# Starting a narrow attention inside the feed-forward ahead of it, and ending it inside the one behind it

**Trace summary.** The page is one execution under the profiler, slowest core; times in us unless marked ns, Lnnn a source line. Parts: engine busy times, 40 slices in busy tenths (PEclk is TensorE's granted clock), DMA queues, the critical chain, the costliest instruction groups (busy, mean ns, idle before and its releaser), DMA issues. The chain is left out here.

```text
span 576.5 us, 12144 instructions; the slowest of 8 cores (566.9 to 576.5 us)
## 1 busy us (share of the span) xinstructions
PE 506.6 (88%) x4964; PEld 404.0 (70%) x4964; DVE 417.7 (72%) x864; ACT 296.0 (51%) x491; POOL 196.0 (34%) x148
## 2 busy tenths in 40 slices
PE   4797679999588798998899999798999987987997
PEld 4575569989467685456688877586687876765785
DVE  4689895674995655995876487677887779787663
ACT  3443253463486635943657554372567553535543
POOL 0244111425478602520132212143124313254553
PEclk9979889999867879896899999997999999999899
DMA  8500014000000000002000000401500000000000
GB/s 247 170 1 1 1 29 142 2 1 1 1 0 2 2 2 0 0 2 79 5 2 3 2 2 1 128 1 59 180 2 2 1 3 2 2 1 1 1 18 18
DMA packets 6932, 16.10 MB, mean 28 GB/s; under 512 B 1823, under 2 KB 3295, under 8 KB 6622
## 3 DMA queue, kind: packets, MB, share of 16 engines
q1 hardware_dynamic: 6878, 15.34, 8.9%
HBM read 14.81 MB, written 0.52 MB: 27 GB/s over the span
## 5 line engine op out<-in xcount | busy, mean ns | idle before, releaser
L1096 POOL TENSOR_TENSOR probL<-probL,invL 128x1024 f32<-128x1024 f32 x16 | 30.4, 1902 | 140.5 <-DVE invL L1391 140.5
L2187 POOL TENSOR_TENSOR h_loM<-hM,h_hiM 126x512 fp32r<-126x512 f32 x28 | 36.3, 1299 | 44.6 <-ACT h_hiM L2312 44.5
L1338 ACT ACTIVATE projL<-bank 128x512 f32<-128x512 f32 x64 | 38.0, 598 | 23.3 <-PE bank L354 11.2
L1497 POOL TENSOR_TENSOR k_masked<-k_stack,ahead_second 96x512 fp32r<-96x512 f32 x29 | 33.2, 1173 | 14.0 <-DVE k_stack L1779 13.9
L1997 ACT ACTIVATE hM<-bank,ahead_scales 128x512 f32<-128x512 f32 x36 | 23.1, 685 | 27.0 <-PE bank L354 27.0
L1944 PEld LDWEIGHTS bank<-w2T,hM 128*128 128x128 f32 x288 | 34.5, 191 | 3.4 <-ACT hM L1997 1.4
L1232 PE MATMUL bank<-probTL,valuesL 64*64 64x64 f32 x1024 | 36.7, 222 | 0.2
L1232 PEld LDWEIGHTS bank<-probTL,valuesL 64*64 64x64 f32 x1024 | 32.9, 134 | 5.3 <-issue 1.1
L1944 PE MATMUL bank<-w2T,hM 128*128 128x128 f32 x288 | 35.2, 276 | 1.0 <-ACT hM L1997 1.0
L1926 POOL TENSOR_TENSOR accM<-accM,partM 128x512 f32<-128x512 f32 x16 | 20.7, 1294 | 36.1 <-DVE partM L2018 35.8
L1267 ACT ACTIVATE headT_hiL<-bank 128x512 fp32r<-128x512 f32 x32 | 17.4, 596 | 28.5 <-PE bank L1232 28.5
(11 more groups left out here) (315 smaller groups left out, 1535.2 us busy)
## 6 DMA issues: line engine op xcount, KB each, us to landing
ahead_second<-in_L0w SPq DMA_DIRECT2D x2, 1152.0 KB, 13.2
ahead_second<-in_L3gate SPq DMA_DIRECT2D x1, 882.0 KB
ahead_second<-in_L3up SPq DMA_DIRECT2D x1, 882.0 KB
ahead_second<-in_L3down SPq DMA_DIRECT2D x1, 882.0 KB
ahead_second<-in_L3owner SPq DMA_DIRECT2D x1, 661.5 KB
x<-in_x SPq DMA_DIRECT2D x2, 256.0 KB, 5.8
wqL<-in_L0wq SPq DMA_DIRECT2D x1, 512.0 KB, 4.5
woL<-in_L0wo SPq DMA_DIRECT2D x1, 512.0 KB, 8.0
```

The lines of the kernel that those rows point to most:

```text
L1096: nc.gpsimd.tensor_tensor(segments(prob[:, n % 2, :]), segments(prob[:, n % 2, :]), per_segment(inv[:, n % 2, :]), ALU.mult).then_inc(*pro ...
L1338: nc.scalar.activation(proj[:, u, :], bank[f"P{u}"][:, :], ACT.Copy, scale=scale if u % 2 == 0 else 1.0).then_inc(*P_kept.add())
L1497: engine.tensor_tensor(k_masked[:, n % 4, :, h, :], segments(k_stack[:, n % 2, :].bitcast(F32)), band_mask[0:ROWS, h:h + 1].unsqueeze(2).t ...
L2187: nc.gpsimd.tensor_tensor(h_lo[:, a % SLOTS, :], h[:, a % 3, :], h_hi[:, a % SLOTS, :].bitcast(F32), ALU.subtract).then_inc(*lo_ready.add())
```

**Starting point.**

- time, median of 3: 573.61 us (573.01 to 584.38)
- the profiled execution: 578.08 us, span 576.5 us on core 7
- spans of the 8 cores: 566.9 to 576.5 us
- busy TensorE (matmul), VectorE, ScalarE, GpSimd: 88%, 72%, 51%, 34% of the span
- ternary experts end (last expert output on TensorE): at about 141 us
- narrow attention ends (last output projection): at about 219 us
- first projection of the wide attention that follows the piecewise stage: at 261.84 us

**Reference program.**

```python
x = x + _L0_ffn_ref(_layernorm(x, axis=-1), ...)             # ternary mixture: all 8 experts and a shared one
x = x + _L1_xattn_ref(_layernorm(x, axis=-1), ctx_768, ...)  # narrow attention
x = x + _L1_ffn_ref(_layernorm(x, axis=-1), ...)             # piecewise-linear GELU

def _L1_xattn_ref(x, y, Wq, bq, Wk, bk, Wv, bv, Wo, bo):
    ...
    q = _split_heads(x @ Wq + bq)
    k = _split_heads(y @ Wk + bk)
    v = _split_heads(y @ Wv + bv)
    scores = jnp.einsum('bhqd,bhkd->bhqk', q, k) * scale
    weights = jax.nn.softmax(scores, axis=-1)
    out = jnp.einsum('bhqk,bhkd->bhqd', weights, v)
    ...
    return out @ Wo + bo
```

**Modification.** The first part of the narrow attention becomes a class, `NarrowHead`. Its weights are split, its values projected, its keys of bands 0 and 1 projected, stacked and masked at fixed steps of the ternary stage, in PSUM banks 2 and 3; the queries of bands 0 and 1 and the first softmax stand at that stage's end. Each projection is evicted once instead of twice: ScalarE makes the scaled low part, and VectorE adds it to the projection in its bank. There is one pair of score banks instead of two, and three slots instead of four for queries and masked keys. Of four masks of a band GpSimd does three and ScalarE one. The tokens' high and low parts are taken from the transpose's bank. The last band's transposes, output, normalisation and projection (`Rest`) are issued among the first group of the piecewise stage, whose banks differ for that, and whose two groups no longer overlap. The `keep_warm` calls in this stretch are gone.

```diff
+def keep_high_tokens(nc, act, c, bank, j, slot, xt_done, xT_ready):
+
+    act.wait_ge(*xt_done.at(j + 1))
+    nc.scalar.activation(c.xT_hi[slot][:, :], bank[:, :], ACT.Copy).then_inc(*xT_ready.add())
+
+
+def keep_low_tokens(nc, dve, c, bank, j, slot, xT_ready, xT_split):
+
+    dve.wait_ge(*xT_ready.at(j + 1))
+    nc.vector.tensor_tensor(c.xT_lo[slot][:, :], bank[:, :], c.xT_hi[slot][:, :].bitcast(F32), ALU.subtract)\
+        .then_inc(*xT_split.add(2))
 
...
+class NarrowHead:
+
+
+    LEAD = 2
...
+        self.q_stack = sb("q_stack", [ROWS, 3, 2 * G * 2 * SEQ], F32R)
+        self.k_masked = sb("k_masked", [ROWS, 3, 2 * G, 4, SEQ], F32R)
+        self.first_k_bank, self.first_v_bank = c.bank[2], c.bank[3]
+        self.k_bank, self.q_bank = c.bank[5], c.bank[4]
...
+        self.s_bank = c.psum[:, 2:4, :]
...
+    def bank_of_k(self, n):
+        return (self.first_k_bank if n < self.LEAD else self.k_bank)[0:self.ROWS, :]
+
+    def bank_of_q(self, n):
+        return (self.first_v_bank if n == 0 else self.first_k_bank if n == 1 else self.q_bank)[0:self.ROWS, :]
...
+    def keep_k(self, act, n):
+        act.wait_ge(*self.K_done.at(n + 1))
+        if n:
+            act.wait_ge(*self.k_stacked.at(n))
+        self.nc.scalar.activation(self.k_off[:, :], self.bank_of_k(n), ACT.Identity, scale=self.raw["low"][0:self.ROWS, 1:2],
+                                  bias=self.k_bias_off[:, n % self.Q:n % self.Q + 1]).then_inc(*self.k_kept.add())
...
+    def stack_k(self, dve, n):
+        dve.wait_ge(*self.k_kept.at(n + 1))
+        if n >= 2:
+            dve.wait_ge(*self.pool_masked.at(3 * (n - 1)))
+            dve.wait_ge(*self.act_masked.at(n - 1))
+        self.nc.vector.scalar_tensor_tensor(out=self.k_stack[:, n % 2, :], in0=self.bank_of_k(n),
+                                            scalar=self.raw["bk"][0:self.ROWS, n % self.Q:n % self.Q + 1],
+                                            in1=self.k_off[:, :].bitcast(F32), op0=ALU.add, op1=ALU.add)\
+            .then_inc(*self.k_stacked.add())
...
+    def mask_on_gpsimd(self, pool, n, h):
+        if h == 0:
+            pool.wait_ge(*self.k_stacked.at(n + 1))
+            if n >= 3:
+                pool.wait_ge(*self.S_done.at(n - 2))
+        keys = self.k_stack[:, n % 2, :].bitcast(F32).rearrange("p (s k) -> p s k", k=SEQ)
+        mask = self.raw["mask"][0:self.ROWS, h:h + 1].unsqueeze(2).to_broadcast([self.ROWS, 2 * G, SEQ])
+        self.nc.gpsimd.tensor_tensor(self.k_masked[:, n % 3, :, h, :], keys, mask, ALU.mult)\
+            .then_inc(*self.pool_masked.add())
+
+    def mask_on_scalar(self, act, n):
+        act.wait_ge(*self.k_stacked.at(n + 1))
+        if n >= 3:
+            act.wait_ge(*self.S_done.at(n - 2))
+        keys = self.k_stack[:, n % 2, :].bitcast(F32).rearrange("p (s k) -> p s k", k=SEQ)
+        self.nc.scalar.activation(self.k_masked[:, n % 3, :, 3, :], keys, ACT.Copy,
+                                  scale=self.raw["mask"][0:self.ROWS, 3:4]).then_inc(*self.act_masked.add())
...
+    def softmax(self, dve, n):
+        slot = n % 2
+        dve.wait_ge(*self.S_done.at(n + 1))
+        scores = self.s_bank.rearrange("p r c -> p (r c)").rearrange("p (s k) -> p s k", k=SEQ)
+        self.nc.vector.tensor_reduce(self.neg_max[:, slot, :], scores, axis=AX.X, op=ALU.max, negate=True)\
+            .then_inc(*self.max_ready.add())
+        dve.wait_ge(*self.max_ready.at(n + 1))
+        self.nc.vector.tensor_tensor(self.prob[:, slot, :].rearrange("p (s k) -> p s k", k=SEQ), scores,
+                                     self.neg_max[:, slot, :].unsqueeze(2).to_broadcast([P, 16, SEQ]), ALU.add)\
+            .then_inc(*self.S_read.add())
+
...
+    def prepare_on_gpsimd(self, pool, i, ex):
+        if i == 0 and ex == 5:
...
+                self.nc.gpsimd.memset(self.sample_and_zeros(slot)[:, :, 1, :].bitcast(F32), 0.0)\
+                    .then_inc(*self.zeros_set.add())
+            pool.wait_ge(*self.zeros_set.at(ex - 5))
+        if i == 1 and ex in (1, 2, 3):
+            self.mask_on_gpsimd(pool, 0, ex - 1)
+            pool.wait_ge(*self.pool_masked.at(ex))
+        if i == 1 and ex in (4, 5, 6):
+            self.mask_on_gpsimd(pool, 1, ex - 4)
+            pool.wait_ge(*self.pool_masked.at(ex))
...
+    def prepare_on_tensor(self, pe, step):
+        if step == 11:
+            pe.wait_ge(*self.c.ahead.narrow_in.at(16 * len(self.raw)))
+            self.nc.tensor.matmul(self.first_k_bank[:, 0:D], self.raw["bv"], self.raw["wo"], start=True, stop=True)\
+                .then_inc(*self.bias_done.add())
+            self.project_v(0)
+        if step == 15:
+            pe.wait_ge(*self.bias_ready.at(1))
+            self.project_k(pe, 0)
+        if step == 20:
+            pe.wait_ge(*self.v_kept.at(2))
+            self.project_v(1)
+        if step == 22:
+            pe.wait_ge(*self.k_stacked.at(1))
+            self.project_k(pe, 1)
+
+    def prepare_on_scalar(self, act, step):
+        if step == 9:
+            act.wait_ge(*self.c.ahead.narrow_in.at(16 * len(self.raw)))
+            for name, kept in (("wk", self.wk_hi), ("wq", self.wq_hi)):
+                self.nc.scalar.activation(kept[:, :], self.raw[name], ACT.Copy).then_inc(*self.high_kept.add())
+        if step == 16:
+            act.wait_ge(*self.bias_off.at(2))
+            self.keep_k(act, 0)
+        if step == 18:
+            self.keep_v(act, 0)
+        if step == 21:
+            self.mask_on_scalar(act, 0)
+        if step == 22:
+            self.keep_v(act, 1)
+        if step == 24:
+            self.keep_k(act, 1)
+        if step == 27:
+            self.mask_on_scalar(act, 1)
+
+    def prepare_on_vector(self, dve, step):
+        vector, raw, ROWS = self.nc.vector, self.raw, self.ROWS
+        if step == 12:
+            for m, (name, high, low) in enumerate((("wk", self.wk_hi, self.wk_lo), ("wq", self.wq_hi, self.wq_lo))):
+                dve.wait_ge(*self.high_kept.at(m + 1))
+                vector.tensor_tensor(low[:, :], raw[name], high[:, :].bitcast(F32), ALU.subtract)\
+                    .then_inc(*self.low_kept.add())
+        if step == 13:
+            for m, (name, off) in enumerate((("bq", self.q_bias_off), ("bk", self.k_bias_off))):
+                vector.tensor_scalar(off[:, :], raw[name][0:ROWS, :], raw["low"][0:ROWS, m:m + 1], None, ALU.mult)\
+                    .then_inc(*self.bias_off.add())
+            dve.wait_ge(*self.bias_done.at(1))
+            vector.tensor_tensor(self.bo_all[:, :], self.first_k_bank[:, 0:D], raw["bo"], ALU.add)\
+                .then_inc(*self.bias_ready.add())
+        if step == 19:
+            self.stack_k(dve, 0)
+        if step == 26:
+            self.stack_k(dve, 1)
...
+        def scores(n):
+            pe.wait_ge(*head.q_stacked.at(max(n + 1, LEAD)))
+            pe.wait_ge(*head.pool_masked.at(3 * (n + 1)))
+            pe.wait_ge(*head.act_masked.at(n + 1))
+            if n:
+                pe.wait_ge(*S_read.at(n))
...
+            last.then_inc(*S_done.add())
...
-        def turn_probs(n, half):
+            if n > LEAD:
+                pe.wait_ge(*head.q_stacked.at(n))
+            head.project_q(pe, n)
+
+        for m in range(NS):
+            if m >= 2:
+                turn_probs(pe, m - 2)
+            scores(m)
+            if m + LEAD < NS:
+                if m:
+                    pe.wait_ge(*head.k_stacked.at(m + LEAD))
+                head.project_k(pe, m + LEAD)
+            if q_after(m) and m != Q - 1:
+                project_q(q_after(m))
+            if m == NS - 2:
+                turn_output(pe, 0)
+            if m >= 2:
+                output(pe, m - 2)
+            if m == Q - 1:
+                pe.wait_ge(*head.q_stacked.at(Q))
+                transpose_group(nc, pe, c, xt_bank, 1, xh_ready, xt_done)
+                pe.wait_ge(*xT_split.at(4))
+                project_q(Q)
+            if m == NS - 2:
+                project_out(pe, 0)
+        turn_probs(pe, NS - 2)
+        output(pe, NS - 2)
+        pe.wait_ge(*head.q_stacked.at(NS))
+        transpose_group(nc, pe, c, xt_bank, NG, xh_ready, xt_done)
...
+    class Rest:
+
+
+        scores_read, done = S_read.at(NS), x_done.at(NG)
...
+            head.softmax(dve, n)
+
         for m in range(NS):
             if m == NS - 2:
-                normalise_output(0)
-            softmax(m)
-            if m + LEAD < NS:
-                stack_parts(m + LEAD)
-        add_output(0)
-        dve.wait_ge(*x_done.at(1))
-        scales.take(dve, 0)
-        normalise_group(nc, dve, c, NG, xh_ready, xt_done)
-        normalise_output(NG - 1)
-        add_output(NG - 1)
-
-    return Stage(nc, tensor, scalar, vector, gpsimd=gpsimd, sync=sync)
+                normalise_output(dve, 0)
+            if m == NS - 1:
+                add_output(dve, 0)
+                dve.wait_ge(*x_done.at(1))
+                scales.take(dve, 0)
+                normalise_group(nc, dve, c, NG, xh_ready, xt_done)
```

(197 more changed lines are left out.)

472 lines of the change are left out of this document (185 added, 287 removed).

**Effect.** Run time went down by 2.7%.

The changed kernel took 557.71 us (median of 4, 557.55 to 559.0), a ratio of 0.9733 to the kernel before, with a 95% interval of 0.9707 to 0.9759. The median of before over all its runs of that comparison reads 578.8 us because two of its four were disturbed; the ratio leaves those out, and the other two, 573.01 and 573.61 us, are what 557.71 is held against: 15.6 us less. The forecast was 548.

The account below looks back on a forecast made before the run. In-order engine chains were taken to bound the narrow attention and its borders, VectorE the piecewise stage. Start -6.5, bands -5, tail -10 and second stage about -4 sum to -25.5: 548 us, range 536 to 563.

Parts of the forecast that it names:

- The start: Before the first scores: keys, masks, values made in expert-stage slack remove 11 us, less about 4.5 of projections; -6.5 us.
- The term for the added work: Expert stage: the projections that TensorE now does there were to add about 4.5 us.
- a chain, and not one full engine: Narrow attention and its two borders: in-order engines waiting on each other set the time; no size of its own.
- The bands: Narrow attention's bands: fewer evictions and GpSimd masks, scores and softmax in series, 4.0 to 4.5 us a band; -5 us.
- The tail: Last band's turn, output and projection move under the piecewise look-ups; -10 of 14 us, VectorE's 6.33 us remaining.
- a second stage that starts without waiting: Piecewise stage: starting without waiting takes about 4 us of its first 12.
- the feared way: Bands without heating: TensorE stays slow, 8.6 us a band, not 5.3; 26 lost, 11 won, 589 us; slower given 0.04.

**Why the prediction was right in direction and wrong in size.**

**The start: the main cause, and mis-sized, low.** The forecast let the first scores come 6.5 us earlier: 11 us of waiting less 4.5 us of projections added to the experts. They came 9.6 us earlier (about 8.5 by the medians of all cores). The measured outcome rests on this: with the preparation alone put back behind the last expert the changed kernel took 572.0 us instead of 557.7, 14.3 us of a gain of 15.6, of which some 3 belong to a put-back start that is slower than the old one. The 11 us were counted from the end of the heating, although heating is itself waiting: from the last expert output (140.93 us) to the first scores (155.92) it was 15.0 us. The term for the added work was close, 5.4 us instead of 4.5.

The forecast also said that a chain, and not one full engine, set the time there. For the start of the kernel before this step does not fit the trace: in its 15.0 us VectorE worked 12.75 (us; busy PE, PEld, DVE, ACT, POOL; clock; DMA share; GB/s):

```profile
140.93:155.92 14.99, 8.52 (x42) 6.12 (x41) 12.75 (x33) 5.86 (x10) 7.95 (x10) 0.94 0.00 1
```

TensorE's last wait of 4.53 us ended on VectorE's masks. The changed kernel gives some of this work to ScalarE and GpSimd and some to the expert stage, where VectorE had worked 38.36 of 61.24 us (79.69 to 140.93); but the moments and roots of the second token group, on VectorE from 148.03 to 151.68 us, only moved, into the bands. The put-back start, with VectorE at work for 7.42 of 17 us, was a chain, and no shorter. So how much of the old start was VectorE's load and how much the chain is read from traces, and no run separates the two.

**The bands: a term that was not there.** The forecast was -5 us, from 4.0 to 4.5 us a band instead of 5.3. Undisturbed bands did come to 3.9 to 5.0 us. But the norm of the second token group was now in VectorE's queue between bands 2 and 3, and one gap between two bands became 13.3 us. With the roots of that norm left out, so that the group was normalised with old ones, the kernel took 553.5 us, 4.2 less, and the gap was 9.9. With start and tail both put back, so that of the change only the band loop and what belongs to it remained, the kernel took 574.6 us, 0.9966 of before (0.9932 to 1.0), and its bands took 49.9 us against 46.4 before (medians over the cores). The step that failed is the one that took the cadence of an undisturbed band for all of them, without placing the norm that had stood in the old start.

**The tail: the largest miss.** The forecast was -10 of a 14 us stretch in which TensorE mostly heats, and -4 us for a second stage that starts without waiting: 14 us. With the tail and the piecewise stage alone put back as before, the kernel took 561.2 us: the move is worth 3.4 us. It saves 12.3 us ahead of the piecewise stage, and that stage then lasts 49.7 us instead of 39.2. The step that failed is the overlap: the tail was to run under the look-ups at the price of VectorE's busy time alone. In the changed stage VectorE works 2.4 us more but is idle for 12.2 us, against 4.2. Its waits for the tail's own products are short (1.51 and 0.36 us). Longer ones stand where the first look-up waits behind the last band's exponentials (2.71 us) and where the second group, whose norm needs the tail and which no longer overlaps the first, begins (3.87 us). Leaving the roots of that norm out made the stage 1.8 us shorter. What the tail and the lost overlap of the two groups cost apart from each other was not tried, and stays open.

**The heating: the feared way did not happen.** The way to a slower end was TensorE at its slow level in every band. On the profiled core of the changed kernel the granted clock was 1.00 in the bands before the gap, 0.77 in it and 1.00 behind it. With 45 heating matmuls in the waits it was 1.00 in the gap too, and the kernel took 558.1 us, as without them.

**The sum.** Forecast: 6.5 at the start and 19 behind it. In the traces (core 4 of before, core 2 of the changed kernel) it was 9.6 at the start and 2.7 behind it. Another 4.0 us came off in the rest of the program, for which the forecast had no term. That the total came no further from the forecast is owed to them and to the start, which gave more than was forecast, and as far as the forecast goes that is luck. Three of its figures do not follow from its own rows: 14 us less the 6.33 that VectorE still has to do is 7.7 and not 10; 0.8 to 1.3 us a band come to 6.4 to 10.4 over eight bands and not to 5; and the slow way lets the start win 11 us where the forecast itself nets 6.5, so that its 589 us should read about 593.

**What to carry to other kernels.**

A stretch in which one engine heats or waits may be the work of another engine. Before counting a wait as removable, list what the other engines' queues did in it (here the second group's norm) and say where each of those instructions will stand afterwards. Preparation that depends only on weights and inputs is a good thing to move into an earlier stage in which the engines that do it have slack: here 15.0 us between the last expert output and the first scores became 5.4 us of work among the experts. A dependent tail moved under the next stage pays only as far as that stage has independent work to cover it: here 10.4 of 12.3 us came back, in a stage whose second half depends on the tail and whose halves no longer overlap.

**What the runs showed that had not been expected.**

Three instructions of VectorE on 128x4 elements took 1.03, 0.96 and 0.95 us, where their like took 0.15 to 0.17, while GpSimd made three masks of 1.0 us each from 165.33 us on; the maximum over PSUM kept its 1.21 to 1.23 us beside masks. So this chain of small instructions paid about a whole mask for each of its steps that met one. The Trainium skill, page "SBUF — State Buffer", section "Who interferes with whom", has VectorE and GpSimd share a pair of SBUF ports under an exclusive lock, and VectorE needs it for two inputs in SBUF, against a GpSimd instruction that reads SBUF, or in its two-port modes. The durations here agree with that, down to about one mask per blocked step.

The rest of the program, behind the narrow attention and the piecewise stage, got 1 to 4 us shorter in every variant, also with start and tail put back (307.4 us against 310.9 on core 4). Its first 20 us on core 0 of the kernel before, as a stretch (columns as above):

```profile
257.92:277.92 20.00, 17.69 (x196) 12.96 (x196) 13.92 (x26) 11.43 (x18) 1.90 (x1) 0.91 0.23 60
```

The same on core 2 of the changed kernel:

```profile
248.96:268.96 20.00, 17.67 (x234) 13.26 (x234) 15.16 (x34) 12.83 (x20) 1.90 (x1) 1.00 0.21 61
```

The granted clock there was 0.91 before and 1.00 after. Of the 4.0 us between core 4 of before and core 2 of the changed kernel, 1.5 come off in the first 6 us: before, six projections there took 0.63 to 0.65 us each, in the changed kernel 0.39 to 0.50. With start and tail put back the clock is 1.00 there too, so neither of these two moves is the cause. Where the other 2.5 us came off was not followed, and stays open.
